# A fused graph layer: the distance features computed as three extra columns of the message product and transposed back

## The edit

The three columns of `w_se` (and one of zeros) are put beside `w_msg`, so that one product of 132 columns for each tile of nodes gives messages and s, with nodes on partitions. The product of 128 repeated columns is gone, and so are `s_mix`, `q`, `q_hi`, `ta`, `tb` and the 128 x 512 operations that made `da` and `db`. In their place small operations (12 to 24 numbers a partition) write the halves into `uv`; eight transposes of 24 columns (`uv_rows`) bring them back to 24 rows in the two banks that later hold the distances, and two ScalarE copies take them to `da` and `db`. TensorE now does messages, conv1, support, transposes; the transposes stand between the support product and the convolution. On ScalarE `nn` moves ahead of `h`, and the copies (`main_dab`) stand where `main_tab` stood.

```diff
+MS = 128 + SE + 1
+KINDS = 8
+ROWS = KINDS * SE
...
-            def main_mix(b):
...
-                act.activation(s_mix[:], bank_y[:], ACT.Identity, bias=der[:, W_NU:W_NU + 1],
-                               scale=rows[:, C_MU:C_MU + 1]).then_inc(S["smix_done"], 1)
...
-            def main_tab(b):
...
-                act.activation(q_hi[:], q[:], ACT.Copy).then_inc(S["qhi_done"], 1)
-                act.activation(ta[:], q[:], ACT.Identity, bias=rows[:, C_BA:C_BA + 1], scale=rows[:, C_AA:C_AA + 1]
-                               ).then_inc(S["tatb_done"], 1)
-                act.activation(tb[:], q[:], ACT.Identity, bias=rows[:, C_BB:C_BB + 1], scale=rows[:, C_AB:C_AB + 1]
-                               ).then_inc(S["tatb_done"], 1)
...
+            def main_s_hi(b):
+
+                act.wait_ge(S["msgv_done"], b + 1)
+                s = ms[:, :, 128:128 + SE].unsqueeze(3).to_broadcast([128, T, SE, 2])
+                if not (isinstance(b, int) and b == 0):
+                    act.wait_ge(S["uv_mm"], b)
+                act.activation(u_part(0), s, ACT.Copy).then_inc(S["shi_rows_done"], 1)
+                act.activation(v_part(0), s, ACT.Copy).then_inc(S["shi_rows_done"], 1)
+
+            def main_dab(b):
+
+                act.wait_ge(S["uv_mm"], b + 1)
+                act.activation(da[0:ROWS, :], bank_a[0][0:ROWS, :], ACT.Copy)
+                act.activation(db[0:ROWS, :], bank_a[1][0:ROWS, :], ACT.Copy).then_inc(S["dadb_done"], 1)
...
-                main_h(b)
-                main_mix(b)
                 if not (isinstance(b, int) and b < 1):
                     tail_n(t)
+                main_s_hi(b)
+                main_h(b)
                 if early:
                     squares_ahead(b, 0)
-                main_tab(b)
+                main_dab(b)
                 main_msg(b)
                 if front:
                     front_support(n)
...
-                dve.tensor_tensor(msg[:], bank_w[:].rearrange("p (t d) -> p t d", t=T), bmsg[:], ALU.add
+                dve.tensor_tensor(ms[:, 0:T - 1, :], bank_w[:, 0:(T - 1) * MS].rearrange("p (t d) -> p t d", t=T - 1),
+                                  bms[:, 0:T - 1, :], ALU.add)
+                dve.tensor_tensor(ms[:, T - 1, :], bank_y[:, 0:MS], bms[:, T - 1, :], ALU.add
                                   ).then_inc(S["msgv_done"], 1)
+
+            def main_s(b):
+
+                s = ms[:, :, 128:128 + SE]
+                dve.wait_ge(S["msgv_done"], b + 1)
+                dve.scalar_tensor_tensor(half_sq[:], s, -0.5, s, ALU.mult, ALU.mult).then_inc(S["half_done"], 1)
+                both = half_sq[:].unsqueeze(3).to_broadcast([128, T, SE, 2])
+                dve.wait_ge(S["half_done"], b + 1)
+                dve.tensor_copy(half_part(0), both).then_inc(S["half_hi_done"], 1)
+                dve.wait_ge(S["half_hi_done"], b + 1)
+                dve.tensor_tensor(half_part(1), both, half_part(0).bitcast(F32), ALU.subtract)
+                dve.wait_ge(S["shi_rows_done"], at(b, 2, 2))
+                twice = s.unsqueeze(3).to_broadcast([128, T, SE, 2])
+                dve.tensor_tensor(u_part(1), twice, u_part(0).bitcast(F32), ALU.subtract)
+                dve.tensor_tensor(v_part(1), twice, v_part(0).bitcast(F32), ALU.subtract).then_inc(S["uv_done"], 1)
...
                 if not first:
                     tail_r(t)
                     tail_n(t)
+                main_msgv(b)
+                main_s(b)
                 main_h(b)
-                main_q(b)
-                main_msgv(b)
...
-                main_dab(b)
...
+            def uv_rows(b, first):
...
+                    pe.wait_ge(S["tr_done"], b)
+                    pe.wait_ge(S["tz_done"], b)
+                pe.wait_ge(S["uv_done"], b + 1)
+                for side in range(2):
+                    for t in range(T):
+                        last = pe.transpose(bank_a[side][0:ROWS, t * 128:(t + 1) * 128],
+                                            uv[:, t, :, :, side].rearrange("p c k -> p (c k)").bitcast(F32), ident[:])
+                last.then_inc(S["uv_mm"], 1)
...
-                passes(bank_x[:], small_hi[:, 0, :], small_lo[:, 0, :], xh[:], xl[:]).then_inc(S["conv1_done"], 1)
                 if not first:
                     pe.wait_ge(S["nm_lo_done"], b)
-                passes(bank_y[:], small_hi[:, 1, :], small_lo[:, 1, :], xh[:], xl[:]).then_inc(S["se_done"], 1)
-                if not first:
                     pe.wait_ge(S["msgv_done"], b)
                 for k in range(T):
                     tile = slice(k * 128, (k + 1) * 128)
-                    ins = passes(bank_w[:, tile], xh[:, tile], xl[:, tile], small_hi[:, 2, :], small_lo[:, 2, :])
+                    out_ap = bank_w[:, k * MS:(k + 1) * MS] if k < T - 1 else bank_y[:, 0:MS]
+                    ins = passes(out_ap, xh[:, tile], xl[:, tile], small_hi[:, 128:], small_lo[:, 128:])
                 ins.then_inc(S["msg_mm"], 1)
+                passes(bank_x[:], small_hi[:, 0:128], small_lo[:, 0:128], xh[:], xl[:]).then_inc(S["conv1_done"], 1)
                 if front:
                     if not first:
                         pe.wait_ge(S["npre_done"], b)
                     front_support(n, 1 - par, loaded)
+                uv_rows(b, first)
```

More of the change, by code:

```diff
@@ L43, with build @@
 PARTS = [(0, T // 2, 1), (T // 2, T, 2)]
[L46 to L81, removed]
+(V_G1, V_B1, V_M1, V_V1, V_G2, V_B2, V_M2, V_V2, V_IR, V_IZ, V_IN, V_HR, V_HZ, V_HN) = range(14)
+N_VEC = 14
+(W_SC1, W_BI1, W_SC2, W_BI2, W_HR, W_HZ, W_HHN) = range(7)
+W_VE, W_RSTD = 7, 9
+N_DER = 11
+MS = 128 + SE + 1
+KINDS = 8
+ROWS = KINDS * SE
+def build(nc, x, adj_t, w_conv2, w_gru, w_small, vectors, b_ms, ident_in, out):
     with ExitStack() as ctx:
@@ L115, in build @@
         gru_lo = sb("gru_lo", [128, 9, 128], F32R)
-        small_hi = sb("small_hi", [128, 3, 128], F32R)
-        small_lo = sb("small_lo", [128, 3, 128], F32R)
+        small_hi = sb("small_hi", [128, 128 + MS], F32R)
+        small_lo = sb("small_lo", [128, 128 + MS], F32R)
         ident = sb("ident", [128, 128])
         vec = sb("vec", [128, N_VEC])
-        rows = sb("rows", [128, 8])
         der = sb("der", [128, N_DER])
-        bmsg = sb("bmsg", [128, T, 128])
+        bms = sb("bms", [128, T, MS])
         neg_half_pow = sb("neg_half_pow", [128, T])
@@ L159, in build @@
         nbias2 = sb("nbias2", [128, T])
+        da = sb("da", [128, N], F32R)
+        db = sb("db", [128, N], F32R)
+        uv = sb("uv", [128, T, SE, KINDS, 2], F32R)
         prep = ExitStack()
@@ L166, in build @@
         gru_st = sb("gru_st", [128, 9, 128], where=prep)
-        small_st = sb("small_st", [128, 3, 128], where=prep)
+        small_st = sb("small_st", [128, 128 + MS], where=prep)
         prep.close()
@@ L172, in build @@
         am_lo = sb("am_lo", [128, T, N], F32R)
-        msg = sb("msg", [128, T, 128])
+        ms = sb("ms", [128, T, MS])
         msg_hi = sb("msg_hi", [128, T, 128], F32R)
         msg_lo = sb("msg_lo", [128, T, 128], F32R)
[L176 to L182, removed]
+        half_sq = sb("half_sq", [128, T, SE])
         cz = sb("cz", [128, N])
@@ L201, in build @@
         y_out = [sb(f"y_out{i}", [128, T, 128]) for i in range(2)]
-        names = """x_early0 x_early1 x_ahead0 x_ahead1 prep_rows prep_ident prep_bmsg prep_w2 prep_gru prep_small prep_vec adj_in0 adj_in1
+        names = """x_early0 x_early1 x_ahead0 x_ahead1 prep_ident prep_bmsg prep_w2 prep_gru prep_small prep_vec adj_in0 adj_in1
             x_in0 x_in1 stored0 stored1
@@ L208, in build @@
             xt_done pow_ns pow_v1 pow_v2 xd_done
-            conv1_done se_done msg_mm ghn_mm conv2_done dist_mm supp_mm srow_mm out_mm nmp_mm
+            conv1_done uv_mm msg_mm ghn_mm conv2_done dist_mm supp_mm srow_mm out_mm nmp_mm
             r_mm z_mm n_mm x1t_mm
-            tr_done tz_done h_done smix_done small_hi_done nn_done msg_hi_done ghn_done tatb_done exp_done
+            tr_done tz_done h_done small_hi_done nn_done msg_hi_done ghn_done shi_rows_done exp_done
             supp_out ss_done th_done xc_hi_done nm_hi_done x1t_out
-            un_done npre_done hhi_done hlo_done hsum_done shi_done slo_done q_done qhi_done da_done dadb_done
+            un_done npre_done hhi_done hlo_done hsum_done shi_done slo_done half_done half_hi_done uv_done ones_done dadb_done
             msgv_done msglo_done gate_done o_done am_done amhi_done amlo_done norm_done rnorm_done fac_done
@@ L233, in row_of, with u_part, v_part, half_part @@
             return dram[b] if isinstance(b, int) else dram[bass.ds(b, 1)].rearrange("a p t d -> (a p) t d")
+        def u_part(low):
+            return uv[:, :, :, 4:6, 0] if low else uv[:, :, :, 0:4:3, 0]
+        def v_part(low):
+            return uv[:, :, :, 3:6:2, 1] if low else uv[:, :, :, 0:5:4, 1]
+        def half_part(low):
+            first = 13 if low else 3
+            return uv[:].rearrange("p t c k s -> p t c (k s)")[:, :, :, first:first + 2]
```

(59 more changed lines are left out.)

## The computation

```python
h = relu(bn(conv1d(xc, conv1_w, 0)))            # xc = x transposed
h = bn(conv1d(h, conv2_w, 8))                   # 17 taps
x_conv = relu(h + xc)
s = x @ w_se.T + b_se                           # 3 numbers for each node
sq = sum(s * s, axis=-1)
dist = sq[:, :, None] + sq[:, None, :] - 2.0 * einsum('bnd,bmd->bnm', s, s)
A = exp(-dist) * mask                           # mask = adj
msg = relu(x @ w_msg.T + b_msg)
x_nmp = einsum('bnm,bmd->bnd', A, msg)
r, z, n = gru_gates(concat(x_conv, x_nmp), x)   # w_ih, w_hh
out = layernorm(x + (1 - z) * n + z * x)
```

## Where the time went without the edit

| what | value |
|---|---|
| median of 3 runs | 469.74 us (469.69 to 469.95) |
| profiled execution | 468.1 us span |
| PE (TensorE matmul) busy | 449.7 us, 96% |
| DVE (VectorE) busy | 370.6 us, 79% |
| ACT (ScalarE) busy | 342.5 us, 73% |
| POOL (GpSimd) busy | 142.6 us, 30% |
| chain that ended last, by engine | PE 86%, DVE 6%, ACT 3%, DMA 2% |
| granted TensorE clock | 9 tenths or more in all slices but the last |
| one step in the loop | 26.79 us (the first exponential starts at 199.81 and at 226.60) |

### Its profile

The page is one execution under the profiler, slowest core; times in us unless marked ns, Lnnn a source line. Parts: engine busy times, 40 slices in busy tenths (PEclk is TensorE's granted clock), DMA queues, the critical chain, the costliest instruction groups (busy, mean ns, idle before and its releaser), DMA issues.

```text
span 468.1 us, 8025 instructions
## 1 busy us (share of the span) xinstructions
PE 449.7 (96%) x2580; PEld 369.0 (79%) x2580; DVE 370.6 (79%) x1000; ACT 342.5 (73%) x821; POOL 142.6 (30%) x140
## 2 busy tenths in 40 slices
PE   7889999999999999999999999999999999999891
PEld 3349888697988879797888879798887979788880
DVE  5787588997969778696978879696977869697766
ACT  6699997788678595857859585766959585785834
POOL 2331364423223141422333142322314242232301
PEclk9999999999999999999999999999999999999996
DMA  8740702130211202030121203012121203000001
GB/s 250 244 147 1 225 1 92 27 108 0 63 74 45 90 28 107 0 118 17 45 90 45 90 0 134 0 55 79 45 90 28 107 0 108 27 22 0 25 0 45
DMA packets 29406, 31.24 MB, mean 67 GB/s; under 512 B 1232, under 2 KB 19408, under 8 KB 29264
## 3 DMA queue, kind: packets, MB, share of 16 engines
q1 hardware_dynamic: 29392, 31.08, 20.4%
HBM read 26.88 MB, written 4.19 MB: 66 GB/s over the span
## 4 chain that ended last, share of the span: by engine, by line
PE 86%; DVE 6%; ACT 3%; DMA 2%; issue 1%; SPq 1%; ACTq 0%; POOL 0%; DVEq 0%; POOLq 0%
PE bank_c L1022 21%; PE bank_p L988 10%; PE bank_p L1022 10%; PE bank_a L979 5%; PE bank_a L978 5%; PE bank_a L980 5%; PE bank_y L978 4%; PE bank_y L980 4%; PE bank_y L979 4%; PE bank_a L1028 3%; DMA w_st<-in_w_conv 2%; PE bank_x L1001 1%; PE bank_p L978 1%; PE bank_p L979 1%; PE bank_p L980 1%; PE bank_w L1008 1%
## 5 line engine op out<-in xcount | busy, mean ns | idle before, releaser
L988 PE MATMUL bank_p<-adj_sb,xt 128*128 128x512 f32 x128 | 58.4, 599 | 1.2 <-POOL xt L330 1.1
L519 ACT ACTIVATE am_hi<-e 128x512 fp32r<-128x512 f32 x64 | 39.0, 647 | 22.6 <-DVE e L850 22.6
L363 POOL TENSOR_TENSOR rstd<-ve,neg_half_pow 128x4 f32<-128x4 f32 (+1 forms) x17 | 16.5, 972 | 116.5 <-DVE ve L759 116.5
L452 ACT ACTIVATE x_rows<-y,nbias,rstd 128x128 f32<-128x128 f32 x64 | 26.4, 484 | 34.6 <-DVE nbias L764 34.6
L352 POOL TENSOR_TENSOR rstd<-ve,neg_half_pow 128x4 f32<-128x4 f32 x16 | 21.6, 1347 | 85.5 <-DVE ve L759 85.5
L1022 PE MATMUL bank_c<-h_hi,conv_hi 128*128 128x256 f32 x288 | 46.7, 306 | 0.3 <-DVE h_lo L814 0.3
L1022 PEld LDWEIGHTS bank_c<-h_hi,conv_hi 128*128 128x128 f32 x288 | 37.4, 189 | 7.6 <-issue 7.2
L850 DVE TENSOR_TENSOR e<-e,adj_sb 128x512 f32<-128x512 f32 x64 | 42.4, 685 | 1.1 <-ACT e L515 1.1
L988 PEld LDWEIGHTS bank_p<-adj_sb,xt 128*128 128x128 f32 x128 | 23.1, 190 | 25.1 <-issue 25.1
L515 ACT ACTIVATE e<-bank_a 128x512 f32<-128x512 f32 x64 | 34.8, 596 | 10.1 <-PE bank_a L1028 10.1
L854 DVE TENSOR_TENSOR am_lo<-e,am_hi 128x512 fp32r<-128x512 f32 x64 | 41.1, 684 | 1.0 <-ACT am_hi L519 0.9
(11 more groups left out here) (193 smaller groups left out, 1307.1 us busy)
## 6 DMA issues: line engine op xcount, KB each, us to landing
adj_sb<-in_adj_t SPq DMA_DIRECT2D x16, 1024.0 KB, 5.3
x_rows<-in_x SPq DMA_DIRECT2D x16, 256.0 KB, 2.9
out<-y_out SPq DMA_DIRECT2D x15, 256.0 KB, 2.4
w_st<-in_w_conv SPq DMA_DIRECT2D x1, 1088.0 KB, 8.8
gru_st<-in_w_gru SPq DMA_DIRECT2D x1, 576.0 KB, 7.9
x_early<-in_x SPq DMA_DIRECT2D x2, 256.0 KB, 7.1
bmsg<-in_b_msg SPq DMA_DIRECT2D x1, 256.0 KB, 13.6
out<-y_out SPq DMA_DIRECT2D x2, 128.0 KB, 1.8
```

Source lines behind the costliest of these rows:

```text
L452: act.activation(x1_rows[par][:, t, :], y1[:, t, :], ACT.Identity, bias=nbias1[:, t:t + 1], scale=rstd1[:, t:t + 1]).then_inc(S["x1_done"], 1)
L519: act.activation(am_hi[:, t, :], e[:, t, :], ACT.Copy).then_inc(S["amhi_done"], 1)
L988: last = pe.matmul(bank_p[:], xt[:, t, :], adj_sb[par][:, t, :], start=t == 0, stop=t == T - 1)
```

## Forecast, written ahead of the run

TensorE was taken to bound the loop, with ScalarE's order deciding its waits: some 14 steps at 0.65 us give 9 us, the last step perhaps 0.5 more; predicted 479 us, range 471.5 to 485.

## Measured

Change in run time: +3.0%.

The kernel takes 483.83 us (483.13 to 483.96) against 469.85 us (469.69 to 470.09) before: a ratio of 1.0295 (1.0281 to 1.031), 14.0 us slower. The profiled execution has a span of 482.1 us against 468.1.

The account below looks back on a forecast made before the run.

Parts of the forecast that it names:

- The outcome and its main cause: Whole kernel: 479 us, slower by over 0.2% at 0.77; ScalarE's copies wait for transposes behind the support product, delaying the exponential.
- TensorE's own work: TensorE in each step: removed product saves 0.70 us, eight transposes cost 0.5 to 0.88; net -0.2 to +0.2 us.
- transposes with 24 columns to load: Eight added TensorE transposes: 0.88 us at 0.11 each, perhaps some 0.5 us with 24 instead of 128 columns to load.
- How late the exponential comes: First exponential on ScalarE in a step: at 228.0 to 228.4 instead of 226.60.
- 3.7 us of ScalarE's work: ScalarE between transposes and first exponential: da, db, msg_hi, supp, about 0.5 us each, and y_out, 1.64; 3.7 us in all.
- The waits: TensorE in each loop step: late exponential exceeds the reserve; step becomes 0.45 to 0.9 us longer, small further waits possible.
- a reserve of 0.8: TensorE: third am_lo tile ends at about 208.94, its matmul starts at 209.74, 0.8 us later.
- no gap: VectorE behind the exponential: no gap to take up lateness, so am_hi, am_lo, squares and norms come 1.2 to 1.7 us late.
- Fourteen steps at 0.65: Loop total: some 14 steps, each 0.65 us longer, give 9 us.
- VectorE was to lose 1 us of work a step: VectorE in each step: loses about 1 us of work.
- the 1 us forecast: ScalarE in each step: loses about 1 us of work.
- The last step: Last step, without a support product to hide the small operations: loses perhaps 0.5 us more.

## Afterwards

### Why the prediction was right, and where a term was wrong

**The outcome and its main cause.** The forecast was 479 us, between 471.5 and 485, and slower; the kernel took 483.83 us against 469.85. The largest part of the 14.0 us is the one forecast: the copies to `da` and `db` wait for transposes that stand behind the support product, all of ScalarE's work ahead of the first exponential follows them, and the exponential comes 1.55 us behind its matmul instead of 0.43, so that TensorE waits in each step of the loop. In the changed kernel, `msg_hi` (the high half of the messages, which needs nothing of the transposes) moved ahead of the copies brought the step from 27.36 to 26.93 us (26.79 in the kernel before), 6.0 us over 14 steps, and the kernel to 475.98 us. In the kernel before, three added ScalarE copies that made the exponential 1.66 us late brought waits to the same places, lengthened the step from 26.79 to 27.38 us, and the kernel to 479.32 us. The rest of the 14.0 us: 0.19 us a step of TensorE's own work, 4.4 us in the last step, and 0.6 us ahead of the first step.

**TensorE's own work, forecast at -0.2 to +0.2 us a step: +0.19.** Without the removed product its stretch is 0.64 us shorter by the marks, not 0.70; the transposes and what stands beside them add 0.83. The forecast left open whether transposes with 24 columns to load would be cheaper than the 0.11 us of those with 128. They are not: eight took 0.87 us, not 0.5. The Trainium skill, page "TensorE: Matmul & The Clock Gate", section "LDWEIGHTS (loading the stationary operand)", lets the load's time grow with its columns alone. By that rule, the trace agrees in that the load itself is shorter (0.10 us with 24 columns, 0.19 with 128), though not in proportion, and the distance from one transpose to the next stayed at 0.11 us.

**How late the exponential comes, forecast at 1.4 to 1.8 us: 1.31.** Counted from the step's first product on x1 (the transposed node features), the exponential starts 1.31 us later than before, 1.12 us of it against its own matmul. Part of the excess is a slip in the sum: transposes done at 224.0 to 224.4 and 3.7 us of ScalarE's work give 227.7 to 228.1, not the 228.0 to 228.4 that it went on with. From the end of the transposes to the exponential the trace has 3.55 us.

**The waits, forecast as 1.2 to 1.7 us of lateness less a reserve of 0.8, so some 0.45 to 0.9 us a step: 0.37.** `am_hi` and `am_lo` are the two halves of the masked exponentials, which ScalarE and VectorE write and TensorE multiplies with the messages. VectorE starts on the second pair of `am_lo` tiles 0.78 us behind TensorE's first such matmul instead of 0.09 us ahead of it: 0.87 us late, so that some of the exponential's 1.12 us were taken up on the way, where the forecast saw no gap. The reserve was read from the end of the third tile (208.94) to the start of its matmul (209.74); but what waits is the load of that matmul's weights, which starts at 209.51, 0.56 us after the tile. The runs agree: two added copies, a delay of 0.70 us, cost 0.08 us a step, and a third, 0.53 us more, cost 0.51, which makes the reserve about 0.6 us. Lateness and reserve were both put too high, and the two errors partly cancel. The step as a whole grew by 0.57 us, inside the forecast's span, because TensorE's own work added 0.19 where the forecast had it around nothing. Fourteen steps at 0.65 were to give 9 us; the trace has 9.0 us over the fifteen steps ahead of the last. That this total fits so well is partly luck.

**VectorE was to lose 1 us of work a step: wrong.** Its busy time rose from 370.6 to 372.3 us. The large operations went, but small ones beside GpSimd's work take 0.66 to 0.79 us instead of 0.17 to 0.20. In the loop this hides behind the support product. ScalarE's busy time fell by 27.5 us, 1.7 us a step, more than the 1 us forecast, while it now stands idle for 2.57 us a step ahead of the copies.

**The last step, forecast at +0.5 us: wrong, +4.4.** This is the term that the forecast mis-sized most. Without a support product TensorE waits 2.68 us for the small operations, and its granted clock then falls to 0.50. With the wait filled by matmuls of zeros the clock stayed at 1.00 and the kernel took 481.26 us, 2.6 less. With GpSimd held back until the small operations were done they took 0.2 us each, the waits were 1.10 and 0.44 us, the clock stayed up too in the profiled execution, and the kernel took 481.09 us. The forecast gave the 0.5 us without a sum, and had neither the hold-up by GpSimd nor the clock in it.

**The first 0.60 us** of the difference lie ahead of the transposes that give the first graph's x1. In both traces these come 11.90 us after the first VectorE operation on the convolution's weights, and that operation, which waits for the weights' DMA, starts at 14.37 us instead of 13.77. Whether this is the change's doing is open: in four later traces of the changed kernel with small edits it starts between 13.73 and 14.72 us, in two of the kernel before with copies added at 13.25 and 13.46.

**Open:** the same wait of 2.68 us left the clock at 1.00 in the profiled execution of the kernel with `msg_hi` first, the fastest of its four (474.26 to 476.93 us), and filling it there gained only 0.3 us. What decides whether the clock falls is not shown.

### What to carry to other kernels

When the input of an engine's work comes to depend on something later, ask what stands behind that work in the engine's own list: the cost here was not the two copies of 0.5 us, but that 2.5 us of unrelated work had to follow them while the engine had stood idle for 2.57 us just ahead. Work in that list that waits for nothing new belongs in the idle time ahead; exchanging two lines gave back 7.9 of 14.0 us, some 6 of them in the steps ahead of the last. When a reserve is read from a trace, read it up to the instruction that really waits, here the weight load and not its matmul (0.56 and not 0.8 us). And cost the last iteration by itself: what a loop hides behind the next item's work stands open there, and a busy TensorE can lose its clock to it, here for 2.6 us.

### What the runs showed of the hardware that was not expected

- A VectorE operation on 12 or 24 numbers a partition took 0.66 to 0.79 us while GpSimd ran an operation on 128 x 265 or 128 x 512, and 0.17 to 0.20 us with GpSimd idle; the first ended with GpSimd's (444.98 and 444.96 us). Holding GpSimd back removed it in all three. The Trainium skill, page "SBUF — State Buffer", section "Who interferes with whom", says that a VectorE instruction with two inputs in SBUF contends with a GpSimd instruction that reads SBUF. By that rule, the trace agrees: each of the three held-up operations has two such inputs.
- After a wait of 2.68 us the granted clock was 0.50, its 1.2 GHz level, from about 446 to 452 us, and eight transposes took 1.87 us instead of 1.04; ahead of the wait TensorE had been busy without a gap. After waits of 1.10 and 0.44 us it stayed at 1.00. It also stayed at 1.00 after a wait of 2.68 us in the profiled execution of the kernel with `msg_hi` first.
- Less work is not less busy time: three VectorE operations of 128 x 512 a step went, and its busy time rose by 1.7 us in all, since an operation that is held up counts as busy.
